# Constants beside VectorE's turnings of inverses and a reordering around the gated delta rule of a two-layer image tower

## The chip, the cores and the metric

The kernel runs as one program on the 8 cores of one Trainium2 chip, two dies of four cores. Each core works on 4 of the 32 images. The metric is the device time of the slowest core in microseconds; before the change three runs gave a median of 593.01 us (591.09 to 593.48).

## What is computed

Each image becomes a 256 x 256 map of edge strengths (a Scharr filter on its gray values), which is then treated as 256 tokens of 256 channels. Two layers follow, each with an attention and a feed-forward part behind a layer norm. The change lies in the attention of the second layer, a delta rule over 16 heads of 16 channels:

```
q, k, v = silu(short_conv(x @ W*.T)); beta = sigmoid(x @ Wb.T); q, k = l2norm(q), l2norm(k)
def step(S, inp):
    q_t, k_t, v_t, b_t = inp
    v_new = (v_t - einsum('bhd,bhdm->bhm', k_t, S)) * b_t[..., None]
    S = S + einsum('bhd,bhm->bhdm', k_t, v_new)
    o_t = einsum('bhd,bhdm->bhm', q_t, S)
    return (S, o_t)
o = o * rsqrt(mean(o * o, axis=-1) + eps) * o_norm_w;  out = o @ Wo.T
```

All is fp32. The last part is a mixture of 8 experts, which is computed for every token.

## The kernel before, in words

Three stages follow each other: `front` (filter, first layer, projections of the second), `delta_rule` and `back` (experts). In `delta_rule` the 256 tokens of an image are cut into 8 chunks of 32. For each chunk and head a 32 x 32 unit lower triangular matrix is inverted by substitution, 31 steps, each a multiplication and a subtraction over 128 lanes (lines 1528 and 1533). VectorE does image 0 (its slots 0 to 30) and then images 2 and 3 together (slots 31 to 61); GpSimd does image 1. The inverse Y then gives W = Y (beta k) and V = Y (beta v), and a scan over chunks carries the state S.

**Image 0's inverse** stands in PSUM. ScalarE copies it out (`y_out`, line 1764), SP stores it (line 1550) and loads it back as four diagonal blocks of a wide matrix (`place`, line 1559). GpSimd's inverse of image 1 takes the same way through SP. Those of images 2 and 3 are turned by VectorE (`turn_lanes`, line 1635, command L) and copied into blocks by ScalarE (`blocks`, line 1760, command b).

**Scores.** In the first part TensorE computes 32 groups of products of q and k, in the order of images 2, 3, 0, 1 (`scores`, line 1858), numbered m = 0 to 31. ScalarE copies each out (`qk_out`, line 1747) and puts one key head for image 0 or 1 behind each of m = 7 to 22 (line 1739). GpSimd masks them (line 1598). `FIRST_PE` and `FIRST_ACT` say behind which m the products of W and V of images 0 and 1, and the turning T of V to tokens, stand in the queues of TensorE and ScalarE. The odd heads of W and V are added by VectorE (`odd_heads`, line 1640) when ScalarE has copied the even ones (line 1771); `FIRST_DVE` says behind which slot of the substitution.

**The scan** of images 0 and 1 has 14 half steps, 0 to 13. An even one is an update on TensorE (line 1930, behind a clearing product at line 1926 in half step 0) and a masked new state on VectorE (line 1668). An odd one is a prediction on TensorE (line 1912, the product of W and the state) and a new u on VectorE (line 1663). Half steps 0 to 3 stand behind VectorE's slots 56, 57, 58 and 60 (`SCAN_AMONG`); the others stand behind the substitution. `BESIDE` is written by hand: for each half step, separated by commas, it names what each engine does behind that half step's own work. W20 is the first of four parts of W of image 2 (TensorE), w2 its even and odd heads (ScalarE and VectorE), T2 and t2 the turning and the copy of V (TensorE and VectorE, lines 1901 and 1652), O04 the carried part of image 0's output (line 1945), which reads the last new u. Each engine takes the commands that it knows, in this order.

**y1** stands for one product of constants (line 2006), 128x256, whose result is read by nobody; y4 for four. In `FIRST_PE`, z4 and z2 are four and two of the same behind image 1's V and T.

W of image 0 waits for the loads of the wide inverse, V for VectorE's odd heads of W, T for the odd heads of V; W of image 1 waits for its own loads and for the copied V of image 0.

Of the kernel before, what the change touches and what calls it, by code (L numbers as in the profile page):

```python
# [6 lines left out]
T = 256  # L7
# [56 lines left out]
def tower(nc, x, scharr, taps, ident, causal, first, parity, place, same_head, head_sum, w_qkv, b_qkv, w_out, b_out,  # L64
# [5 lines left out]
    with ExitStack() as ctx:  # L70
# [12 lines left out]
        for n in ("a", "b"):  # L83
            for i in range(2):
# [20 lines left out]
        loads = Loads(small, experts, ctx.enter_context(nc.semaphore("expert_stage_loaded")),  # L105
                      ctx.enter_context(nc.semaphore("expert_weights_loaded")))
        delta_rule(nc, NB, shared, banks, path, lead, wide, wo_h2, loads)
        middle.close()
        back(nc, NB, shared, tiles, lead, loads, h_dram, out)
# [1251 lines left out]
def delta_rule(nc, NB, shared, banks, path, lead, wide, wo_h2, loads):  # L1361
# [13 lines left out]
    with ExitStack() as ctx:  # L1375
# [85 lines left out]
        def place_of(i):  # L1461
# [6 lines left out]


        IN_ORDER = (2, 3, 0, 1)  # L1470
        FIRST_PE = {23: [("W", 0)], 25: [("V", 0)], 27: [("T", 0)], 30: [("W", 1)],
                    31: [("V", 1), ("z", 4), ("T", 1), ("z", 2)]}
        FIRST_ACT = {23: [("w", 0)], 25: [("v", 0)], 27: [("t", 0)], 30: [("w", 1)], 31: [("v", 1), ("t", 1)]}
        FIRST_DVE = {43: ("w", 0), 46: ("v", 0), 51: ("w", 1), 53: ("v", 1)}
        SCAN_AMONG = {56: 0, 57: 1, 58: 2, 60: 3}

        BESIDE = ("y1,y1,y1,L2 b2 y1,L3 b3 y1,y1,W20 W21,W22 W23,V20 V21 w2,V22 V23 W30,v2 W31 W32,T2 W33 V30,t2 w3 V31 V32 V33,v3 T3 O04 t3",
                  "O00,O01,O02,O03,O14 O10 e0,O11 K0,O12 n0,O13,q0 y1,e1 R0,K1 r0 n1,y1,q1 y1,R1 r1")
        LAST = "m0 O24 O20 O21 O22 O23 e2 P0 a0 K2 O34 O30 O31 O32 O33 n2 q2 e3 l0 K3 R2 X0 r2 x0 n3 q3 R3 r3"

        def works(text):
            return [("y", int(w[1:])) if w[0] == "y" else (w[0], *(int(i) for i in w[1:])) for w in text.split()]
# [3 lines left out]
        for p in range(NB // 2):  # L1486
            for step, beside in enumerate(BESIDE[p].split(",")):
                REST += [("s", p, step)] + works(beside)
# [24 lines left out]
        def multiply(eng, unit, n, i):  # L1513

            entries, row, _, prod = parts(n, i)
            if i == 0:
                eng.wait_ge(s_lk[n], 16 * QUADS)
                if n == 0:
                    eng.wait_ge(s_one, 2)
                elif n == ON_POOL:  # L1520
                    eng.wait_ge(s_eye, 4)
                else:
                    eng.wait_ge(s_lk[n + 1], 16 * QUADS)
                    eng.wait_ge(s_inv[0], 2 * STEPS)
                    eng.wait_ge(s_y, Y_IN[NB - 1])
            else:
                eng.wait_ge(s_inv[n], 2 * i)
            unit.tensor_tensor(prod, row, entries, ALU.mult).then_inc(s_inv[n], 1)

        def subtract(eng, unit, n, i):  # L1530
            _, _, behind, prod = parts(n, i)
            eng.wait_ge(s_inv[n], 2 * i + 1)
            unit.tensor_tensor(behind, behind, prod, ALU.subtract).then_inc(s_inv[n], 1)
# [89 lines left out]
        def _(dve):  # L1623
# [80 lines left out]
            def normed(n):  # L1704
# [15 lines left out]
                       14: (path.kk_out, dve, 3, kk), 16: (path.weigh, dve, 3)}  # L1720
            between.update({slot: (DO[what], n) for slot, (what, n) in FIRST_DVE.items()})
            for slot in range(2 * STEPS):
# [11 lines left out]
        def _(sc):  # L1734
            A = nc.scalar.activation

            def keys_one_head(n, heads, done=None):
                for h in heads:
                    last = A(k_head[n][:, :, h, :], k[n], ACT.Copy, scale=head_sum[:, h:h + 1])  # L1739
                if done is not None:  # L1740
                    last.then_inc(done, 1)

            def qk_out(n, i):
                m = number(n, i)
                c, a, h = place_of(i)
                sc.wait_ge(s_g, m + 1)
                A(mq[n][:, a, c * HB + h:c * HB + h + GH, :], bank_of(m)[:, :].rearrange("p (h t) -> p h t", h=GH),
                  ACT.Copy).then_inc(s_qk, 1)

            def y_in(n):  # L1750
                sc.wait_ge(s_eye, 2)
                sc.wait_ge(path.s_akv if n == 2 else path.s_kk, NB)
                A(in_psum[n], one[:, :, :].rearrange("p s t -> p (s t)"), ACT.Copy).then_inc(s_y, 1)
# [8 lines left out]
            def y_out(n):  # L1762
                sc.wait_ge(s_inv[n], 2 * STEPS)
                A(stored_from[n].rearrange("p s t -> p (s t)"), in_psum[n], ACT.Copy).then_inc(s_y, 1)
# [61 lines left out]
            for m in range(1, NB * GROUPS):  # L1826
                qk_out(IN_ORDER[m // GROUPS], m % GROUPS)
                if m in (GROUPS, GROUPS + 1):
                    y_in(m - GROUPS + 2)
                if m == 14:  # L1830
                    y_out(0)
                done, head = divmod(m + 1, GROUPS)
                if done in (1, 2):
                    if head == 0:
                        sc.wait_ge(s_g, done * GROUPS)
                    keys_one_head(done - 1, (head,), s_again if head == HB - 1 else None)
                for what, n in FIRST_ACT.get(m, ()):
                    DO[what](n)
# [5 lines left out]
        def _(pe):  # L1844
            mm, tr = nc.tensor.matmul, nc.tensor.transpose

            def scores(n, i):
                m = number(n, i)
                c, a, h = place_of(i)
                half = slice(a * P, (a + 1) * P)  # L1850
                if i == 0 and n < 2:
                    pe.wait_ge(s_again, n + 1)
                if m == ALONE + 1:
                    pe.wait_ge(path.s_sums, NB)
                elif m:
                    pe.wait_ge(s_qk, m - 1 if m > ALONE else m)
                for j in range(GH):
                    last = mm(bank_of(m)[:, j * P:(j + 1) * P], k_head[n][:, c, h + j, half], q[n][:, c, half],  # L1858
                              start=True, stop=True)
                last.then_inc(s_g, 1)  # L1860
# [159 lines left out]
            for m in range(1, NB * GROUPS):  # L2020
                scores(IN_ORDER[m // GROUPS], m % GROUPS)
                for what, n in FIRST_PE.get(m, ()):
                    if what == "T":
# [361 lines left out]
```

## Time and profile before

| | |
|---|---|
| median of three runs | 593.01 us |
| profiled execution | 593.72 us |
| span of its slowest core (core 3) | 591.9 us |
| spans of the eight cores | 581.4 to 591.9 us |
| TensorE busy on core 3 | 522.0 us (88%) |
| VectorE, ScalarE, GpSimd busy | 350.5, 197.2, 170.7 us |
| `delta_rule` on core 3 | from about 304 to about 461 us |

The rows below are of core 3 where nothing else is said. In a timeline row the columns are: start, duration, engine, line, operation, what is written and read, shape, how many records, and in brackets the engine's idle time before it and what ended that. A matmul in fp32 leaves two records. The granted clock is 1.00 at 2.4 GHz and 0.50 at 1.2 GHz.

### The profile page before, as it was taken

What the parts mean: (1) busy time and instruction counts of PE and PEld (TensorE: products, weight loads), DVE (VectorE), ACT (ScalarE), POOL (GpSimd) and SP (SyncE); (2) the same over time, 40 slices, a digit from 0 to 9 for tenths busy, and PEclk for the clock granted to TensorE, in tenths of its full rate; (3) what the DMA queues carried; (4) which work ended last, traced back from release to release, by engine and by line L of the source; (5) the groups of instructions that cost most, each with busy time, mean ns of one, the idle gap of its engine ahead of it and who ended that gap; (6) DMA issues with size and microseconds to landing.
All of it is one profiled execution on the core that took longest, in us unless ns stands there. A gap on an engine that the chain in (4) does not pass through costs nothing. (4 is left out here: it accounts for less than half of the span.)

```text
span 591.9 us, 9461 instructions; the slowest of 8 cores (581.4 to 591.9 us)
## 1 busy us (share of the span) xinstructions
PE 522.0 (88%) x3862; PEld 409.0 (69%) x3862; DVE 350.5 (59%) x774; ACT 197.2 (33%) x310; POOL 170.7 (29%) x196
## 2 busy tenths in 40 slices
PE   9999977989998878787958888998995999999997
PEld 7776645656665646555746788677764888888885
DVE  6143587655598647938799989844455433334422
ACT  0024312612351252243655875061123222222221
POOL 0110100114422711231547889980000210201000
PEclk9998699989999988997968979969998899999999
DMA  5702000200000000000134634002600100000000
GB/s 147 182 0 56 2 0 1 56 1 19 1 2 1 19 0 2 19 0 1 55 47 96 112 73 108 1 2 83 204 1 2 35 1 18 19 18 2 19 0 18
DMA packets 43836, 21.02 MB, mean 36 GB/s; under 512 B 30591, under 2 KB 42385, under 8 KB 43793
## 3 DMA queue, kind: packets, MB, share of 16 engines
q1 hardware_dynamic: 43572, 20.36, 13.6%
q8 instruction: 30, 0.49, 0.3%
q10 hardware_dynamic: 221, 0.06, 0.1%
q14 instruction: 13, 0.11, 0.1%
HBM read 15.17 MB, written 5.24 MB: 34 GB/s over the span
## 5 line engine op out<-in xcount | busy, mean ns | idle before, releaser
L54 POOL TENSOR_TENSOR idle_pool<-idle_pool 1x1 f32<-1x1 f32 x14 | 4.8, 342 | 204.3 <-DVE ln_mv L784 202.6
L2281 PE MATMUL m_pH<-lanes_then_lead_in,head_then_expert_weights 128*128 128x256 f32 x256 | 62.9, 390 | 0.0
L2290 PE MATMUL m_pY<-head_then_expert_weights,m_hid 128*128 128x256 f32 x256 | 60.3, 379 | 0.0
L2185 DVE SCALAR_TENSOR_TENSOR m_acc<-m_pY,m_gate,m_acc 128x256 f32<-128x256 f32 x56 | 24.5, 479 | 59.7 <-PE m_pY L2290 59.7
L2226 ACT ACTIVATE m_hid<-m_pH,m_bi 128x256 f32<-128x256 f32 x64 | 26.8, 470 | 82.7 <-PE m_pH L2281 82.7
L2281 PEld LDWEIGHTS m_pH<-lanes_then_lead_in,head_then_expert_weights 128*128 128x128 f32 x256 | 48.8, 195 | 7.7 <-issue 1.3
L2290 PEld LDWEIGHTS m_pY<-head_then_expert_weights,m_hid 128*128 128x128 f32 x256 | 48.4, 190 | 6.5
L818 DVE TENSOR_TENSOR att<-p_ab,causal 128x768 f32<-128x768 f32 x32 | 30.4, 951 | 27.0 <-PE p_ab L1200 26.8
L1598 POOL TENSOR_TENSOR d_qk_causal<-d_qk_causal,causal 128x512 f32<-128x512 f32 x32 | 39.4, 1287 | 0.0
L1200 PE MATMUL p_ab<-feats 64*128 64x256 f32 (+1 forms) x256 | 30.3, 356 | 7.1 <-DVE att L818 7.1
L1200 PEld LDWEIGHTS p_ab<-feats 64*128 64x128 f32 x256 | 22.5, 190 | 18.2 <-DVE att L818 9.4
L1135 PE MATMUL p_c<-idle_pe 128*128 128x256 f32 x120 | 30.2, 393 | 0.0
L54 POOL TENSOR_TENSOR m_idle_pool<-m_idle_pool 1x1 f32<-1x1 f32 x4 | 0.7, 182 | 98.9 <-DVE m_mv L382 98.9
L1040 ACT ACTIVATE fsq<-p_ab,sqscale 128x1024 f32<-128x1024 f32 x16 | 17.8, 1114 | 34.0 <-PE p_ab L1181 34.0
L1135 PE MATMUL p_ab<-idle_pe 128*128 128x256 f32 x96 | 25.4, 426 | 0.0
L1168 PE MATMUL p_pair<-gray,band 66*64 66x256 f32 x192 | 24.9, 414 | 0.0
L1135 PEld LDWEIGHTS p_c<-idle_pe 128*128 128x128 f32 x120 | 21.5, 189 | 4.2
L1135 PEld LDWEIGHTS p_ab<-idle_pe 128*128 128x128 f32 x96 | 20.4, 217 | 5.6 <-issue 2.4
L902 DVE SCALAR_TENSOR_TENSOR yc<-raw,cwh,yc 128x256 f32<-128x256 f32 x54 | 24.1, 514 | 0.0
L1181 PE MATMUL p_ab<-qk_then_one_head,omblk 32*128 32x256 f32 x128 | 21.0, 451 | 3.2 <-ACT fexp L1041 3.2
L1334 PE MATMUL p_pair<-xT,w 128*128 128x256 f32 x96 | 22.9, 388 | 0.9 <-ACT xT L1101 0.7
L1858 PE MATMUL p_d<-qkv_of_images,head_then_expert_weights 128*128 128x128 f32 x128 | 19.5, 300 | 3.6 <-ACT head_then_expert_weights L1739 2.7
(292 smaller groups left out, 1086.2 us busy)
## 6 DMA issues: line engine op xcount, KB each, us to landing
head_then_expert_weights<-in_w_in SPq DMA_DIRECT2D x1, 2048.0 KB, 10.5
head_then_expert_weights<-in_w_dn SPq DMA_DIRECT2D x1, 2048.0 KB, 16.3
xin<-in_x SPq DMA_DIRECT2D x12, 132.0 KB
xin<-in_x SPq DMA_DIRECT2D x24, 65.0 KB
scr_lanes_k<-d_kk_of_chunks SPq DMA_DIRECT2D x3, 512.0 KB, 4.1
scr_h<-h SPq DMA_DIRECT2D x4, 256.0 KB, 2.2
lanes_then_lead_in<-scr_lanes_k SPq DMA_DIRECT2D x8, 128.0 KB, 3.5
d_squares<-scr_lanes_k SPq DMA_DIRECT2D x8, 128.0 KB, 3.5
```

The lines of the kernel that those rows point to most:

```text
L818: nc.vector.tensor_tensor(att[:, w % 2, :, :], psc[:, :, 0:T + P], causal[:, :].unsqueeze(1).to_broadcast([P, 2, T + P]), ALU.mult).then_i ...
L902: last = nc.vector.scalar_tensor_tensor(yc[:, o, :], raw[:, o, k:k + T], cwh[:, o, k:k + 1], yc[:, o, :], ALU.mult, ALU.add)
L1135: mm(dst, idle_pe[:, T:T + P], idle_pe[:, 0:T], start=True, stop=True)
L1168: last = mm(pf[j * TR:(j + 1) * TR, f, i * C:(i + 1) * C], band[:, dx, f, :], gray[:, 2 * i + j, dx:dx + C], start=(dx == 0), stop=(dx == 2))
L1181: last = mm(pfe[:, i, k * T:(k + 1) * T], omblk[rows, k, :, :], qkT[rows, 2 * which + k, :], start=True, stop=True)
L1200: last = mm(psc[:, i, cols], feats[rows, 1, PAIR_OF[w], keys], feats[rows, 0, PAIR_OF[w], queries], start=True, stop=True)
L1334: last = mm(pf[:, r % 2, o * T:(o + 1) * T], w1[:, k, (2 * r + o) * P:(2 * r + o + 1) * P], xT3[:, k, :], start=(k == 0), stop=(k == CT - 1))
L1598: TT(heads, heads, causal[:, 0:P].unsqueeze(1).to_broadcast([P, GH, P]), ALU.mult).then_inc(s_mq, 1)
L2185: last = nc.vector.scalar_tensor_tensor(acc[:, t, :], pY[e % 2][:, t, :], gate[parity][:, t, e:e + 1], (acc if e else h3[parity])[:, t, :] ...
L2226: last = A(hid[:, e % 2, c, :], pH[e % 2][:, c, :], ACT.Gelu_apprx_tanh, bias=bi[:, e, c:c + 1])
L2281: last = mm(pH[e % 2][:, f, :], wi[:, e, c, f * P:(f + 1) * P], xT[parity][:, c, :], start=(c == 0), stop=(c == CT - 1))
L2290: last = mm(pY[e % 2][:, t, :], hid[:, e % 2, c, t * P:(t + 1) * P], wd[:, e, c, :], start=(c == 0), stop=(c == CT - 1))
```

## The change

The products of image 0's W, V and T move from behind scores 23, 25 and 27 to behind 24, 26 and 28, on TensorE and ScalarE; VectorE's odd heads of W and V of image 0 move one slot back each. The copy of image 0's inverse out of PSUM moves from behind score 14 to behind score 16. Half steps 3 and 4 of the first scan get four products of constants in place of one each. The odd heads of image 3's V (v3) move from half step 13 to the end of half step 12, which on VectorE is ahead of the last new u of images 0 and 1; on ScalarE their even half keeps its place.

```diff
--- before.py
+++ after.py
@@ -1468,13 +1468,13 @@
 
 
         IN_ORDER = (2, 3, 0, 1)
-        FIRST_PE = {23: [("W", 0)], 25: [("V", 0)], 27: [("T", 0)], 30: [("W", 1)],
+        FIRST_PE = {24: [("W", 0)], 26: [("V", 0)], 28: [("T", 0)], 30: [("W", 1)],
                     31: [("V", 1), ("z", 4), ("T", 1), ("z", 2)]}
-        FIRST_ACT = {23: [("w", 0)], 25: [("v", 0)], 27: [("t", 0)], 30: [("w", 1)], 31: [("v", 1), ("t", 1)]}
-        FIRST_DVE = {43: ("w", 0), 46: ("v", 0), 51: ("w", 1), 53: ("v", 1)}
+        FIRST_ACT = {24: [("w", 0)], 26: [("v", 0)], 28: [("t", 0)], 30: [("w", 1)], 31: [("v", 1), ("t", 1)]}
+        FIRST_DVE = {44: ("w", 0), 47: ("v", 0), 51: ("w", 1), 53: ("v", 1)}
         SCAN_AMONG = {56: 0, 57: 1, 58: 2, 60: 3}
 
-        BESIDE = ("y1,y1,y1,L2 b2 y1,L3 b3 y1,y1,W20 W21,W22 W23,V20 V21 w2,V22 V23 W30,v2 W31 W32,T2 W33 V30,t2 w3 V31 V32 V33,v3 T3 O04 t3",
+        BESIDE = ("y1,y1,y1,L2 b2 y4,L3 b3 y4,y1,W20 W21,W22 W23,V20 V21 w2,V22 V23 W30,v2 W31 W32,T2 W33 V30,t2 w3 V31 V32 V33 v3,T3 O04 t3",
                   "O00,O01,O02,O03,O14 O10 e0,O11 K0,O12 n0,O13,q0 y1,e1 R0,K1 r0 n1,y1,q1 y1,R1 r1")
         LAST = "m0 O24 O20 O21 O22 O23 e2 P0 a0 K2 O34 O30 O31 O32 O33 n2 q2 e3 l0 K3 R2 X0 r2 x0 n3 q3 R3 r3"
 
@@ -1827,7 +1827,7 @@
                 qk_out(IN_ORDER[m // GROUPS], m % GROUPS)
                 if m in (GROUPS, GROUPS + 1):
                     y_in(m - GROUPS + 2)
-                if m == 14:
+                if m == 16:
                     y_out(0)
                 done, head = divmod(m + 1, GROUPS)
                 if done in (1, 2):
```

## Rows read from the trace of the kernel before

**Rows 1.** Cores 1, 3, 7: span, mean granted clock.

```profile
core 1: 589.2 us, clock 0.941
...
core 3: 591.9 us, clock 0.936
...
core 7: 590.1 us, clock 0.935
```

**Rows 2.** Windows, core 3 (window, length, busy by engine, clock, DMA).

```profile
374.36:381.92 7.56, 7.11 (x41) 4.77 (x40) 6.08 (x14) 0.00 (x0) 7.56 (x7) 1.00 0.00 0
...
384.00:385.90 1.90, 0.70 (x3) 0.30 (x2) 1.90 (x3) 0.49 (x1) 1.90 (x2) 1.00 0.00 0
385.90:396.10 10.20, 10.15 (x90) 7.94 (x90) 3.90 (x4) 7.95 (x8) 10.20 (x10) 0.51 0.01 2
```

**Rows 3.** Timeline of core 3, constants, turning, prediction, new u.

```profile
371.14 1.99 PE L2006 MATMUL p_c<-causal,ident 128*128 128x256 f32 x8
...
381.92 0.70 PE L2006 MATMUL p_pair<-causal,ident 128*128 128x256 f32 x2
...
382.92 1.15 PE L1930 MATMUL p_d<-qkv_of_images,g_k_tok 32*128 32x128 f32 x8 [0.29 <-DVE qkv_of_images L1663]
...
383.42 1.96 DVE L1635 STREAM_TRANSPOSE d_squares<-p_ab 128x1024 f32<-128x1024 f32 x1
...
385.95 1.81 PE L1912 MATMUL p_c<-d_state,qkv_of_images 128*32 128x128 f32 x8 [1.25 <-DVE d_state L1668]
...
387.79 0.69 DVE L1663 TENSOR_TENSOR qkv_of_images<-qkv_of_images,p_c 32x512 f32<-32x512 f32 x1
```

**Rows 4.** Timeline of core 1, turning, prediction, copy of image 2's V.

```profile
385.43 1.96 DVE L1635 STREAM_TRANSPOSE d_squares<-p_ab 128x1024 f32<-128x1024 f32 x1
...
387.96 1.06 PE L1912 MATMUL p_c<-d_state,qkv_of_images 128*32 128x128 f32 x8 [1.25 <-DVE d_state L1668]
...
405.35 0.68 DVE L1652 COPY qkv_of_images<-p_ab 128x512 f32<-128x512 f32 x1
```

**Rows 5.** VectorE, core 3: copy of V; core 7: turning and copy.

```profile
406.99 0.68 DVE L1652 COPY qkv_of_images<-p_ab 128x512 f32<-128x512 f32 x1
...
384.16 1.95 DVE L1635 STREAM_TRANSPOSE d_squares<-p_ab 128x1024 f32<-128x1024 f32 x1
...
406.17 0.68 DVE L1652 COPY qkv_of_images<-p_ab 128x512 f32<-128x512 f32 x1
```

**Rows 6.** Timeline of core 3, copy of the inverse, scores, W, its odd heads.

```profile
340.70 1.02 ACT L1764 ACTIVATE lanes_then_lead_in<-p_pair 128x1024 f32<-128x1024 f32 x1 [1.14 <-DVE p_pair L1533]
...
342.38 2.08 PE L1858 MATMUL p_d<-qkv_of_images,head_then_expert_weights 128*128 128x128 f32 x8 [2.71 <-ACT head_then_expert_weights L1739]
...
353.12 2.03 PE L1887 MATMUL p_pair<-d_inverse_wide,g_ak_and_bv 128*32 128x128 f32 x64
...
355.91 0.75 DVE L1640 SCALAR_TENSOR_TENSOR qkv_of_images<-p_pair,parity,qkv_of_images 128x512 f32<-128x512 f32 x1 [1.27 <-ACT qkv_of_images L1771]
```

**Rows 7.** Loads of image 0's wide inverse on SP's queue, core 3.

```profile
L1559 SPq DMA_DIRECT2D d_inverse_wide<-scr_lanes_y x4: 338/598/689, 344.9 to 346.6; - x4
...
DMA to landing us min/median/max: 2.6/3.5/4.2
```

**Rows 8.** VectorE of core 1, odd heads of image 0's W.

```profile
357.94 0.75 DVE L1640 SCALAR_TENSOR_TENSOR qkv_of_images<-p_pair,parity,qkv_of_images 128x512 f32<-128x512 f32 x1 [0.24 <-ACT qkv_of_images L1771]
```

**Rows 9.** VectorE of core 3, odd heads of image 0's V, image 1's W.

```profile
360.80 0.74 DVE L1640 SCALAR_TENSOR_TENSOR d_kk_of_chunks<-p_pair,parity,d_kk_of_chunks 128x512 f32<-128x512 f32 x1
...
368.39 0.74 DVE L1640 SCALAR_TENSOR_TENSOR qkv_of_images<-p_pair,parity,qkv_of_images 128x512 f32<-128x512 f32 x1
```

**Rows 10.** Timeline of core 3, last new u, odd heads, next update.

```profile
408.76 0.69 DVE L1663 TENSOR_TENSOR qkv_of_images<-qkv_of_images,p_c 32x512 f32<-32x512 f32 x1 [0.43 <-PE p_c L1912]
...
409.48 0.75 DVE L1640 SCALAR_TENSOR_TENSOR d_kk_of_chunks<-p_pair,parity,d_kk_of_chunks 128x512 f32<-128x512 f32 x1
...
411.77 1.12 PE L1926 MATMUL p_ab<-d_inverse_wide,g_k_tok 32*128 32x512 f32 x2
```

## The prediction

> **What bounds the kernel now.** I read the spans of the cores first, since the time is that of the slowest. It is core 3 with 591.9 us; core 7 has 590.1 and core 1 has 589.2 [rows 1]. So a saving on core 3 alone is worth 2.7 us at most, until core 1 is the slowest. The profiled execution took 593.72 us, 1.82 above its slowest span and 0.71 above the median of the runs, 593.01.
>
> Next come the windows of core 3 around VectorE's two turnings (line 1635). From 374.36 to 381.92 TensorE is busy 7.11 of 7.56 us at a granted clock of 1.00, which is 2.4 GHz. From 384.00 to 385.90 it is busy 0.70 of 1.90. From 385.90 to 396.10 the clock is 0.51, so nearly all of it at 1.2 GHz [rows 2]. The timeline shows why it was idle: the new state must wait behind the first turning of 1.96 us, so the next prediction (line 1912) starts only at 385.95, after 1.25 idle, and takes 1.81 us [rows 3]. On core 1 the same instruction, after the same gap, takes 1.06 [rows 4]: there the clock did not fall. What it costs is the time from the start of the first turning to the copy of image 2's V (line 1652): core 1 needs 405.35 - 385.43 = 19.92 us [rows 4], core 3 needs 406.99 - 383.42 = 23.57, core 7 needs 406.17 - 384.16 = 22.01 [rows 5]. The fall costs core 3 3.65 us, core 7 2.09, core 1 nothing.
>
> Before that VectorE is the bound: its substitution runs without a pause from 340.7 on, except where it waits for W and V. Behind the copy the recurrence is a chain between TensorE and VectorE, and the end is all TensorE, so what is won by the copy stays won.
>
> **The constants beside the turnings.** Two commands y1 become y4, six more products of 128x256. One such product takes 0.70 us (two records), four at 371.14 take 1.99 (eight records) [rows 3], so each further one costs 0.43 and three cost 1.29. In step 3 the four start where the one does, at 381.92, and hold TensorE to about 383.65; the update (line 1930) that starts at 382.92 now starts 0.7 later and ends near 384.8 [rows 3]. Its reader, the new state, stands behind the turning that ends at 385.38, so this costs nothing. In step 4 the four run from there to about 386.5, so the prediction starts 0.55 later than 385.95. At 2.4 GHz it ends at 386.5 + 1.06 = 387.56, and its reader is the new u at 387.79, which stands behind the second turning [rows 3, 4]. The cover left is 0.2 us. If it is gone, each further tenth is on the path. What the constants cost is thus 0; what they bring, if they hold the clock, is 3.65 on core 3, 2.09 on core 7, 0 on core 1. The bounds are nothing and these numbers; I take them in full, because the busy stretch ahead of the gap kept its clock [rows 2] and the gap is what is filled.
>
> Against this stands a rule. The Trainium skill, "TensorE: Matmul & The Clock Gate", section "Loop structure matters more than you think", has it that VectorE's copying of a result between bursts of matmuls does not cost TensorE its clock, and that a long wait for a DMA does. By it the fall has another cause and the constants bring nothing; it is the first rival below.
>
> **Image 0's inverse, W and V.** ScalarE copies the inverse out (line 1764) two products later. Now it waits for VectorE and starts at 340.70; TensorE is idle for 2.71 us behind it and goes on at 342.38, where eight records take 2.08 us [rows 6], as at the low clock. After the change two pairs of a key head and a copied score pass first, which is 2.2 us of ScalarE's work less the 1.14 that it waits for now [rows 6]; so the copy ends about 1.15 us later (an estimate), without a wait, and TensorE's stall becomes its 1.02 us. The later copy also moves the store and the four loads of the wide inverse on SP's queue. They are issued from 344.9 to 346.6 and land within 4.2 us, by 350.8 at the latest [rows 7]; 1.15 later is 352.0. W starts at 353.12 now [rows 6], and would be reached near 350.8, so it may wait for the load, and still begins sooner. VectorE reads W at 355.91 after a wait that is 1.27 us on core 3 and 0.24 on core 1 [rows 6, 8]. Three substitution steps stand between that row and V's at 360.80 [rows 6, 9], (4.89 - 0.68)/3 = 1.40 us each. Without its wait VectorE would be there at 354.64, and one step later at 356.04. From W's start to the end of that wait it is 2.79 us (353.12 to 355.91), so W must start by 353.25, and it does even if the load lands at 352.0. The wait goes: 1.27 on core 3, 0.24 on core 1. What is late next is image 1's W: VectorE comes to V at 360.93 and the turning of V follows, but only two products of scores, not three, stand between it and image 1's W, so that W starts some 0.7 sooner than now. VectorE takes it at 368.39 with no wait now [rows 9], and 1.27 sooner it would still find it, or miss it by 0.1; its loads hang on GpSimd's substitution, which the change does not touch. I take 1.2 for core 3, between 0 (the loads are late) and 1.27, and 0 for core 7.
>
> **Odd heads of image 3's V.** Now new u runs at 408.76, the odd heads at 409.48, and the next update starts at 411.77 [rows 10]. After the change the heads come first, 0.72 sooner, as soon as their even half is there; new u ends about 0.6 later, near 410.1. It is read by the products of the carried state, which TensorE reaches behind the turning of V anyway, near 410.1. So the update moves by 0.6 us at most and by 0 at least (if those products become the last wait). I take 0.6, since turn and copy of V are 1.3 us that start 0.72 sooner. It holds on every core.
>
> **The sum**, against the profiled execution: core 3: 591.9 - 3.65 - 1.2 - 0.6 = 586.45. Core 7: 590.1 - 2.09 - 0.6 = 587.4. Core 1: 589.2 - 0.24 - 0.6 = 588.35, and it is now the slowest. 588.35 + 1.82 = 590.2 us. From the copy to the end core 1 took 183.85 us, core 7 183.9, but core 3 184.9 [rows 1, 4, 5]; part of such a loss will fall on the late core in another execution, so I add 0.3: **590.5 us**, 0.4% under the median.
>
> **The rivals.** First, the clock falls all the same (the page's rule, or another gap). For it speaks that five of eight cores fell and three did not, at the same gap. Core 3 keeps its 3.65: 590.1 + 1.82 = 591.9 us. Chance 0.18.
>
> Second, a new stall ahead of image 0's V. It waits for VectorE's odd heads of W, which end no sooner than 356.04 + 0.75 = 356.8, while TensorE may be through with W (2.03 us from 351 on) and two products of scores by 354.5: up to 2.3 us idle. An idle time of 2.71 had the low clock behind it [rows 6]. If that comes here, V takes 2 us more and the scores up to 1.7 more; 2 of these 3.7 us are covered by VectorE's three steps, and it waits up to 1.7: 588.35 + 1.7 + 1.82 = 591.9 us. Against it speaks that the stall is shorter and falls between dense products. Chance 0.14.
>
> Third, slower. If TensorE is already at 1.2 GHz when the constants of step 3 begin, four of them take 3.4 us in place of 1.7, twice, and the update and prediction among them also double: 381.92 + 3.4 + 2.1 + 3.4 + 1.8 = 392.5 for the prediction's end where new u now starts at 387.79, so 4.7 lost, and about half of core 3's 3.65 behind it. On core 1: 588.35 + 4.7 + 1.8 + 1.82 = 596.7 us. It decides only if a late core comes into step 3 at the low clock; the stretch up to 381.92 has 1.00 [rows 2]. Chance 0.05.
>
> **The numbers.** The forecast has 0.63. Its own values run from 588.5 to 591.5, since the late core differs from run to run. The range reaches over the first two rivals, with 1.3 for the spread that the runs before show (591.09 to 593.48), and leaves out the third: 588.2 to 593.2. A measurement of this kernel tells 0.5%, about 3 us, from no change; faster by more means below 590.04. That is somewhat under the forecast, and takes 0.38 (0.36 of the forecast's 0.63, the rest from the rivals). Slower by more takes 0.04, from the third rival. The same: 0.58.
>
> **What would show it.** In the windows after the first turning every core should have a granted clock near 1.00, the prediction there should take 1.06 us, and turning to copy 19.9 us on all cores. VectorE's wait for image 0's W should be gone, and the update at the end of the first scan 0.6 us sooner. It is wrong if a core shows 0.5 behind the turnings, or if image 1's W is waited for on core 1.

## The result, and the profile after

The kernel after the change takes 590.70 us in the median, the kernel before 593.01 (11 runs of each). The ratio is 0.9954 with a 95% interval of 0.9937 to 0.9971: a gain of 2.3 to 2.7 us, 0.46%. Some executions of most kernels here, between 599 and 659 us, have several cores at a lower granted clock; the ratios leave them out. The profiled execution took 588.52 us.

Its spans (span and mean granted clock; cores 1, 3 and 6):

```profile
core 1: 584.1 us, clock 0.944
...
core 3: 586.0 us, clock 0.943
...
core 6: 586.3 us, clock 0.944
```

The slowest core now needs 586.3 us where it was 591.9 [rows 1], and the eight lie between 584.1 and 586.3. Averaged over the cores the span is 585.09 us, before it was 587.68, so 2.59 less. Taking the same marks on every core, this divides into:

| Stretch, mean of 8 cores (us) | before | after | difference |
|---|---|---|---|
| start to VectorE's first step on images 2 and 3 | 339.47 | 339.88 | +0.41 |
| that step to the first turning (line 1635) | 42.27 | 41.51 | -0.76 |
| first turning to the copy of image 2's V (line 1652) | 21.20 | 19.95 | -1.25 |
| that copy to the next update (line 1926) | 4.78 | 4.32 | -0.46 |
| that update to the end | 179.96 | 179.43 | -0.53 |

Three stretches are where the change lies. The first row lies ahead of all of it and the last behind it; what they gave and took nearly cancels.

**Around the turnings.** The windows of core 6, the slowest, on the stretch of [rows 2] (window, length, busy time of TensorE's products, its weight loads, VectorE, ScalarE, GpSimd, SyncE's queue left out, then the granted clock, DMA share, GB/s):

```profile
382.00:384.00 2.00, 2.00 (x13) 1.58 (x12) 1.90 (x4) 0.00 (x0) 2.00 (x2) 1.00 0.00 0
384.00:386.00 2.00, 2.00 (x12) 1.58 (x10) 2.00 (x3) 1.21 (x2) 2.00 (x3) 1.00 0.00 0
386.00:396.00 10.00, 9.84 (x185) 8.60 (x186) 5.29 (x7) 7.97 (x9) 10.00 (x9) 1.00 0.01 3
```

The clock is 1.00 throughout, where core 3 had 0.51 behind the turning, and TensorE is busy 2.00 of 2.00 in both windows in which it used to stand. The timeline of the same core shows what fills them, to be held against [rows 3, 4]:

```profile
381.26 1.99 PE L2006 MATMUL p_pair<-causal,ident 128*128 128x256 f32 x8
...
382.76 1.98 DVE L1635 STREAM_TRANSPOSE d_squares<-p_ab 128x1024 f32<-128x1024 f32 x1
...
383.19 1.15 PE L1930 MATMUL p_d<-qkv_of_images,g_k_tok 32*128 32x128 f32 x8
...
384.27 1.99 PE L2006 MATMUL p_pair<-causal,ident 128*128 128x256 f32 x8
...
386.19 1.06 PE L1912 MATMUL p_c<-d_state,qkv_of_images 128*32 128x128 f32 x8
...
387.29 0.69 DVE L1663 TENSOR_TENSOR qkv_of_images<-qkv_of_images,p_c 32x512 f32<-32x512 f32 x1 [0.19 <-PE p_c L1912]
```

The constants at 384.27 (x8, 1.99) run up to the prediction (line 1912) at 386.19, which takes 1.06 as on core 1 before, not 1.81; it does so on all eight cores. VectorE's new u now waits 0.19 for it, and 0.16 to 0.19 on all cores. From turning to copy it is 402.71 - 382.76 = 19.95 us, and 19.94 to 19.95 on all eight cores; before, three had 19.92 and five had 20.30 to 23.58.

**Image 0's inverse and W.** Timeline of core 6, to be held against [rows 6]:

```profile
341.93 1.16 PE L1858 MATMUL p_d<-qkv_of_images,head_then_expert_weights 128*128 128x128 f32 x8 [0.55 <-ACT head_then_expert_weights L1739]
...
343.62 1.02 ACT L1764 ACTIVATE lanes_then_lead_in<-p_pair 128x1024 f32<-128x1024 f32 x1
...
345.78 1.16 PE L1858 MATMUL p_c<-qkv_of_images,head_then_expert_weights 128*128 128x128 f32 x8 [0.85 <-ACT d_qk_causal L1747]
...
351.88 1.16 PE L1858 MATMUL p_d<-qkv_of_images,head_then_expert_weights 128*128 128x128 f32 x8 [0.55 <-ACT head_then_expert_weights L1739]
...
353.16 2.03 PE L1887 MATMUL p_pair<-d_inverse_wide,g_ak_and_bv 128*32 128x128 f32 x64
...
356.70 0.74 DVE L1640 SCALAR_TENSOR_TENSOR qkv_of_images<-p_pair,parity,qkv_of_images 128x512 f32<-128x512 f32 x1
```

The inverse is copied at 343.62 without a wait. TensorE's one stall of 2.71 is now three, of 0.55, 0.85 and 0.55, and scores behind them take 1.16, not 2.08. VectorE finds W at 356.70 with no wait; so do all cores but core 5 (0.22). In the mean of the cores this wait was 0.59 us before and is 0.03 now. Image 1's W is another matter. On VectorE of core 0, the odd heads of image 0's W and then of image 1's:

```profile
354.15 0.74 DVE L1640 SCALAR_TENSOR_TENSOR qkv_of_images<-p_pair,parity,qkv_of_images 128x512 f32<-128x512 f32 x1
...
365.79 0.75 DVE L1640 SCALAR_TENSOR_TENSOR qkv_of_images<-p_pair,parity,qkv_of_images 128x512 f32<-128x512 f32 x1 [0.53 <-ACT qkv_of_images L1771]
```

Image 1's W is waited for 0.53 here, 0.64 on core 2 and 0.74 on core 3, where nothing was on those cores before [rows 9]. But before the change it was waited for too, 1.48, 0.22 and 1.12 us on cores 5, 6 and 7, where nothing is now: in the mean 0.35 before and 0.24 after. So it did not come in place of the other wait. Of the 0.76 us of this stretch, 0.56 are image 0's W and 0.11 image 1's.

**The end of the first scan.** Timeline of core 6, against [rows 10]:

```profile
402.71 0.68 DVE L1652 COPY qkv_of_images<-p_ab 128x512 f32<-128x512 f32 x1
...
404.35 0.75 DVE L1640 SCALAR_TENSOR_TENSOR d_kk_of_chunks<-p_pair,parity,d_kk_of_chunks 128x512 f32<-128x512 f32 x1 [0.30 <-ACT d_kk_of_chunks L1771]
405.13 0.69 DVE L1663 TENSOR_TENSOR qkv_of_images<-qkv_of_images,p_c 32x512 f32<-32x512 f32 x1
...
405.97 1.13 PE L1945 MATMUL p_pair<-qkv_of_images,lanes_then_lead_in 128*128 128x128 f32 x8 [0.16 <-DVE qkv_of_images L1663]
...
407.03 1.12 PE L1926 MATMUL p_ab<-d_inverse_wide,g_k_tok 32*128 32x512 f32 x2
```

The odd heads of image 3's V (404.35) stand ahead of the new u (405.13), and the update comes 4.32 us behind the copy of V (before 4.78, on core 3 411.77 - 406.99 [rows 5, 10]).

### The profile page after: what moved, and what is told of

Its sections match the earlier page's. It is cut to its first block and busy times, and to the rows that moved or that the text cites. A ratio compares the mean times of both kernels' runs of the same rounds, so it can differ in the third digit from the quotient of the medians.

```text
span 586.3 us, 9485 instructions; the slowest of 8 cores (584.1 to 586.3 us)
## 1 busy us (share of the span) xinstructions
PE 519.9 (89%) x3874; PEld 406.9 (69%) x3874; DVE 350.9 (60%) x774; ACT 196.8 (34%) x310; POOL 170.8 (29%) x196
## 5 line engine op out<-in xcount | busy, mean ns | idle before, releaser
L1334 PE MATMUL p_pair<-xT,w 128*128 128x256 f32 x96 | 24.6, 409 | 0.9 <-ACT xT L1101 0.7
L1215 PE MATMUL p_c<-att,vv 128*32 128x128 f32 x384 | 13.8, 277 | 9.9 <-DVE att L818 9.8
```

The costliest lines, as they stand in the source:

```text
L1334: last = mm(pf[:, r % 2, o * T:(o + 1) * T], w1[:, k, (2 * r + o) * P:(2 * r + o + 1) * P], xT3[:, k, :], start=(k == 0), stop=(k == CT - 1))
```

## The experiments

Each is given by its edit, against the kernel before or after. The marks are those of the table above. Each ratio is to the kernel before in the same round of runs: its median was 592.70 us for a1 to a4, 593.25 for b1, b2, b5 and c1, and 594.84, on another chip, for b3, b4, c2 and d1.

**The constants alone** (before, with this edit):

```diff
-        BESIDE = ("y1,y1,y1,L2 b2 y1,L3 b3 y1,
+        BESIDE = ("y1,y1,y1,L2 b2 y4,L3 b3 y4,
```

> The kernel before with the four constants in half steps 3 and 4 alone. If the idle time beside the turnings is what brings the clock down, every core shows a granted clock near 1.00 for the 12 us behind the first turning, the first turning to the copy of image 2's V is 19.95 us on every core (in the kernel before 19.9 to 23.6), and the time falls by 1.5 to 2.5 us. If the clock falls for another reason (the rule on VectorE's copies), some cores still show 0.5 there and 22 us or more, and the time is that of before.

591.63 us, ratio 0.9978 [0.9956, 0.9999]. From turning to copy all eight cores need 19.95 to 19.96 us; the clock falls on no core behind the turnings. The other two stretches stay as they were (42.04 and 4.78). The constants do this by themselves; the two places were not tried one without the other.

**The odd heads of image 3's V alone** (before, with `V33,v3 T3` made `V33 v3,T3`):

> The kernel before with the odd heads of image 3's V ahead of the last new u, alone. From the copy of image 2's V to the next update (line 1926) it takes 4.32 us in place of 4.78 on every core, and the time falls by about 0.5 us. If the products of the carried state were the bound, nothing would be won.

593.71 us, ratio 1.0009 [0.9982, 1.0036]. The copy is followed by the update after 4.32 us on every core, so the step acts on its own; with y1 left in place, seven of eight cores fell again (20.40 to 22.15 from turning to copy). 0.46 us is under what this comparison resolves, and the time shows nothing of it.

**Image 0's inverse, W and V alone** (before, with these edits, and `FIRST_ACT` changed like `FIRST_PE`):

```diff
-        FIRST_PE = {23: [("W", 0)], 25: [("V", 0)], 27: [("T", 0)],
+        FIRST_PE = {24: [("W", 0)], 26: [("V", 0)], 28: [("T", 0)],
...
-        FIRST_DVE = {43: ("w", 0), 46: ("v", 0),
+        FIRST_DVE = {44: ("w", 0), 47: ("v", 0),
...
-                if m == 14:
+                if m == 16:
```

> The kernel before with image 0's inverse, W, V and T moved, alone. From VectorE's first step on images 2 and 3 to the first turning it takes 41.2 to 42.0 us in place of 41.5 to 43.0, and the time falls by 0 to 1 us, since the clock still falls beside the turnings on most cores. If the shift mattered more than the constants, it would fall by 2 us.

591.17 us, ratio 0.9975 [0.9945, 1.0006]. From first step to turning it is 41.47 us, 0.80 less than before, as in the full change. Only two of eight cores fell behind the turnings, with y1 still there: whether a core falls is not the same from one kernel to the next, and eight cores of one execution are few. By its ratio this step alone is about as good as the constants, but its interval holds 1.

**The pause at the end filled too.** An idle time of 3.55 us is left on TensorE at the end of `delta_rule`, and all cores run at 0.50 behind it. Windows of TensorE on core 6 of the kernel after (window, length, busy, granted clock, DMA share, GB/s), and the product that ends the pause:

```profile
448.00:450.00 2.00, 0.00 (x0) 1.00 0.00 0
450.00:452.00 2.00, 0.66 (x4) 0.97 0.00 0
...
454.00:456.00 2.00, 2.00 (x6) 0.50 0.26 82
```

```profile
450.54 0.66 PE L1976 MATMUL p_ab<-ident,d_squares 128*128 128x128 f32 x4 [3.55 <-DVE d_squares L1689]
```

The edit puts thirteen products into the gaps of that stretch (after, with this edit, the start of the line left out; `y3`, `y8` and `y2` are three, eight and two of them):

```diff
-        ... n2 q2 e3 l0 K3 R2 X0 r2 x0 n3 q3 R3 r3"
+        ... n2 q2 e3 l0 y3 K3 R2 X0 y8 r2 x0 n3 q3 R3 y2 r3"
```

> The changed kernel with constants at the end of the delta rule too: three ahead of the turning of image 3's output, eight behind the last turning of x, two behind the last turning of the output. In the changed kernel TensorE is idle for 3.5 us ahead of that last turning and the clock is 0.50 for about 8 us behind it, on every core. If idle time beside VectorE brings the clock down here too, that stretch is at 1.00 and the time falls by 2 to 4 us against the changed kernel, to 587 to 589. If the fall there has another cause, or the constants delay the last turning, it stays at 590.5 or rises by up to 1 us.

612.03 us in the median of 7 runs; one had 587.77, the other six 610.47 to 613.23. The clock did hold, and cores 0 to 3 of the profiled execution have spans of 580.7 to 583.1. Cores 4 to 7 have 606.1 to 608.7. TensorE of core 0, then of core 4:

```profile
452.00:456.00 4.00, 4.00 (x20) 1.00 0.04 12
480.00:500.00 20.00, 20.00 (x97) 1.00 0.09 27
```

```profile
452.00:456.00 4.00, 4.00 (x21) 1.00 0.08 27
456.00:460.00 4.00, 4.00 (x19) 0.94 0.00 0
460.00:464.00 4.00, 4.00 (x18) 0.81 0.22 66
480.00:500.00 20.00, 20.00 (x79) 0.81 0.04 15
```

Core 4 goes from 1.00 to 0.94 to 0.81 and stays at 0.81 in the dense products of `back`: 79 records in 20 us where core 0 has 97. That is 25 us lost for 3 gained: from the update to the end cores 0 to 3 need 176.3 us, the others 201.6 to 202.2, and in the kernel after it was 179.4. Of the six long executions two had cores 4 to 7 at the longer span, one had cores 0, 1, 6 and 7, and three had one pair of neighbours.

**One product in each place again** (after, with `y4` back to `y1`, all else kept):

> The changed kernel with one constant each in half steps 3 and 4, as before; the rest of the change stays. If the constants keep the clock up, some cores show 0.5 behind the turnings again and take 20.3 to 23.6 us from the first turning to the copy of image 2's V, and the time is 1 to 2 us above that of the changed kernel (591.5 to 592.5). If the earlier start of the scan alone kept it up, all cores show 19.9 and the time is that of the changed kernel.

592.26 us in the median, ratio 0.9974 [0.9955, 0.9993]: without its constants the change keeps about as much as either part alone. Of the six cores that ran undisturbed four fell (21.57 to 23.58 us from turning to copy), two had 19.93. The other two cores of that execution ran at 0.81 for most of the time from 320 to 452 us and are not counted.

**No product at all** (after, with `L2 b2 y4,L3 b3 y4` made `L2 b2,L3 b3`):

> The changed kernel with no constant at all in half steps 3 and 4. By the theory of the idle time the clock falls on most or all of the eight cores there, five or more (before: five), with 22 to 24 us from turning to copy. If the clock falls for another reason, it is as many as before or none.

592.58 us in one run. All eight cores fell, 22.14 to 23.33 us from turning to copy, behind an idle time of 1.82 to 1.87 us. Core 3 in the windows around the turnings (columns as for core 6 above):

```profile
382.00:384.00 2.00, 1.15 (x8) 0.96 (x8) 1.90 (x4) 0.00 (x0) 2.00 (x2) 1.00 0.00 0
384.00:385.70 1.70, 0.00 (x0) 0.00 (x0) 1.70 (x3) 0.52 (x1) 1.70 (x3) 1.00 0.00 0
385.70:388.00 2.30, 2.21 (x10) 1.29 (x10) 2.27 (x2) 2.25 (x3) 2.30 (x2) 0.71 0.00 0
388.00:396.00 8.00, 7.67 (x97) 6.82 (x101) 1.79 (x4) 6.37 (x7) 8.00 (x8) 0.66 0.01 2
```

and in the timeline, the second turning, the prediction and the copy:

```profile
385.59 1.96 DVE L1635 STREAM_TRANSPOSE d_squares<-p_ab 128x1024 f32<-128x1024 f32 x1
...
385.72 1.06 PE L1912 MATMUL p_c<-d_state,qkv_of_images 128*32 128x128 f32 x8 [1.86 <-DVE d_state L1668]
...
405.43 0.68 DVE L1652 COPY qkv_of_images<-p_ab 128x512 f32<-128x512 f32 x1
```

TensorE stands for 1.86 us, keeps 1.00 while it stands, and has 0.71 and 0.66 behind it. So the fall came behind this idle time and not ahead of it.

**Eight in the second place** (after, with `L2 b2 y4,L3 b3 y8`):

> The changed kernel with eight constants in half step 4 in place of four: 1.7 us more of TensorE's time. With four, VectorE already waits 0.17 us for the prediction there, so the cover is gone and all of it shows: 21.65 us from turning to copy in place of 19.95, at a clock of 1.00, and 1.5 us more in the time, 592. If the cover were larger, less.

593.79 us, ratio 1.0003 [0.9978, 1.0027]; 21.67 to 21.68 us from turning to copy on all cores, at clock 1.00. Core 0, the constants of both places without a gap, the prediction, the new u:

```profile
381.55 3.72 PE L2006 MATMUL p_pair<-causal,ident 128*128 128x256 f32 x16
...
385.20 1.06 PE L1912 MATMUL p_c<-d_state,qkv_of_images 128*32 128x128 f32 x8
...
386.30 0.69 DVE L1663 TENSOR_TENSOR qkv_of_images<-qkv_of_images,p_c 32x512 f32<-32x512 f32 x1 [1.90 <-PE p_c L1912]
```

The new u waits 1.90 for the prediction, where it waits 0.17 with four. So four more products, 1.73 us, lie on the path in full: the cover ends at four, and the products beyond it cost as much as a middling fall (0.4 to 3.65 us on the cores of the kernel before). The time is 0.49 points of ratio above that of the kernel after, 2.9 us give or take 1.8, in which the 1.73 lie.

**The inverse later, W and V where they were** (before, with `m == 16` only):

> The kernel before with only the copy of image 0's inverse two products later. If the wait for the odd heads of W (0.2 to 1.3 us before) came from TensorE's stall behind that copy, it is gone or smaller, and the 42.3 us (mean of cores) from VectorE's first step on images 2 and 3 to the first turning fall by up to 0.4. If the later loads of the inverse are the bound, W starts with a wait for them and the odd heads wait 1 us or more on every core.

591.71 us in one run, from which no gain or loss can be told. From first step to turning the cores need 41.19 to 44.71 us, 42.75 in the mean, 0.5 more than before. TensorE and VectorE of core 1, W and its odd heads:

```profile
352.04 2.02 PE L1887 MATMUL p_pair<-d_inverse_wide,g_ak_and_bv 128*32 128x128 f32 x64 [2.55 <-DMA d_inverse_wide<-scr_lanes_y]
...
354.84 0.75 DVE L1640 SCALAR_TENSOR_TENSOR qkv_of_images<-p_pair,parity,qkv_of_images 128x512 f32<-128x512 f32 x1 [2.17 <-ACT qkv_of_images L1771]
```

W is reached before its loads have landed, stands 2.55, and VectorE waits 2.17. On all eight cores W stood 1.21 to 2.55 us for its loads, before on none. VectorE's wait for image 0's W is 0.56 us in the mean of the cores, before it was 0.59: nothing is won. The 0.5 more of the stretch belongs to image 1's W, for which cores 3 and 4 waited 2.85 and 3.43 us in this one execution.

**W and V later, the inverse where it was** (before, with the three tables `FIRST_PE`, `FIRST_ACT` and `FIRST_DVE` only):

> The kernel before with W, V, T and their odd heads one or two products later, the copy of the inverse where it was. The wait for the odd heads of W is gone, since VectorE asks 1.4 us later and W starts 0.9 to 1.1 later. From the first step on images 2 and 3 to the first turning it takes 41.5 to 42.3 us. If it is as long as before, the copy's place is what counted.

616.36 us as the median of two runs, 593.97 and 638.75, of which the first is to be compared. Core 3, the copy of the inverse, the scores behind it, the odd heads of W:

```profile
341.17 1.02 ACT L1764 ACTIVATE lanes_then_lead_in<-p_pair 128x1024 f32<-128x1024 f32 x1 [0.58 <-DVE p_pair L1533]
...
342.86 2.07 PE L1858 MATMUL p_d<-qkv_of_images,head_then_expert_weights 128*128 128x128 f32 x8 [2.15 <-ACT head_then_expert_weights L1739]
...
357.11 0.75 DVE L1640 SCALAR_TENSOR_TENSOR qkv_of_images<-p_pair,parity,qkv_of_images 128x512 f32<-128x512 f32 x1 [0.53 <-ACT qkv_of_images L1771]
```

The stall of TensorE is still 2.15 (up to 2.86 on other cores) with slow scores behind it, W comes later still, and VectorE waits 0.44 to 1.49 on most cores. From first step to turning it is 41.97 us in the mean. VectorE's wait for image 0's W is 0.62 us in the mean, no less than before; that the stretch is 0.3 shorter comes from image 1's W, waited for 0.04 us in the mean where it was 0.35.

So each half alone leaves the wait for image 0's W as it was (0.56 and 0.62 us). The nine profiles that have both halves show 0.00 to 0.03; the three with neither (before, a1, a2) show 0.26 to 0.59. The later inverse removes the stall, and the later W gives its loads their time: with both, W stands for them 0.58 us at most. The wait for image 1's W goes from 0.17 to 0.79 us in the mean in the nine profiles, 0.35 to 0.72 in the three, and most of the spread of the stretch comes with it. The stretch has means of 41.41 to 42.08 us with both halves and 42.04 to 42.41 with neither, on average 0.6 less.

**Four constants in the pause at the end** (after, with `R2 X0 y4 r2`):

> The changed kernel with four constants behind the last turning of x, in place of the eight, three and two of the kernel that filled all of the end. That one kept the clock at 1.00 up to 456 us and then four cores went to a granted clock of 0.81 for the rest and took 25 us more. If that comes from the pause that was filled, four constants leave 1.8 us of it: the clock falls to 0.5 for a shorter time or not at all, no die goes to 0.81 more often than in the kernel before, and the time is 588.5 to 590.5. If any constant here is too many, most executions take about 611.

591.55 us is the median of nine runs. Three of them took 649.58 to 658.55 us, with the four cores of one die at mean clocks of 0.78 to 0.84; the median of the other six is 589.60, their ratio 0.9946 [0.9920, 0.9973], no different from after. Of the kernel before, 3 of 25 runs of that round were long, up to 604.84 us; whether the constants make long runs more frequent cannot be told from nine. From the update to the end the cores need 177.82 to 179.49 us, 0.5 less than after in the mean. The clock still falls; core 0:

```profile
454.00:456.00 2.00, 1.04 (x5) 0.63 0.00 0
456.00:458.00 2.00, 2.00 (x7) 0.50 0.47 131
```

**Eight in the same place** (after, with `R2 X0 y8 r2`):

> The changed kernel with eight constants behind the last turning of x and nothing else at the end. With four there most executions stayed at the level of the changed kernel and the clock still fell; with eight, three and two it did not fall and four cores went to 0.81 in most executions. If the filled pause is what matters, eight alone hold the clock at 1.00 through 456 us, the stretch behind the first scan's end is 2.7 us shorter, and half or more of the executions take about 611. If the sum of the constants matters, the stretch is as short and few do.

588.57 us in the median of 5 runs (586.98 to 591.82), ratio to before 0.9904 [0.9871, 0.9937]. From the update to the end the cores need 176.09 to 178.72 us, after the change it was 178.98 to 180.16; the means differ by 2.5 us. TensorE of core 6, then of core 2:

```profile
448.00:450.00 2.00, 2.00 (x11) 1.00 0.00 0
450.00:452.00 2.00, 0.92 (x6) 1.00 0.00 0
...
454.00:456.00 2.00, 2.00 (x11) 1.00 0.26 91
...
460.00:575.00 115.00, 115.00 (x549) 1.00 0.04 12
```

```profile
462.00:464.00 2.00, 2.00 (x9) 0.81 0.00 0
```

Core 6 keeps 1.00 through `back`. Cores 1 and 3 still fell to 0.50 for a few microseconds, and cores 0 to 3 had a granted clock of 0.81 for about 5 us each, between 460 and 471 us. It did not last, and none of the five executions took 600 us or more, against the expectation of about 611 in half of them. It has the lowest median and ratio of the study; on the same chip d1 below has 592.55. What five executions cannot say is how often it would meet the lasting 0.81 that a4 met in six of seven.

**The odd heads of image 3's V back in their place** (after, with `V33,v3 T3`):

> The changed kernel with the odd heads of image 3's V behind the last new u again. From the copy of image 2's V to the next update it takes 4.78 us on every core in place of 4.32, and the time is 0.46 us above the changed kernel's, 591.0 to 591.5, which is less than the runs can tell.

592.55 us against 594.84 for the kernel before on that chip, ratio 0.9957 [0.9940, 0.9975]; the full change has 0.9954. The copy is followed by the update after 4.78 us on every core again. What this step brings to the time stays below what can be told. In this profile, too, all eight cores have a short stretch at 0.81 in `back`, about 5 us on cores 0 to 3 and 15.2 us on cores 4 to 7. Core 4:

```profile
470.00:484.00 14.00, 14.00 (x59) 0.81 0.00 1
```

## Why the prediction came out

The forecast was 590.5 us, the median is 590.7. That the two agree to 0.2 us is partly luck: three of the terms were off, and the core from which the last figure was worked out was not the slowest.

**The constants keep the clock: held.** The forecast took the full 3.65 and 2.09 us, on the ground that the busy stretch ahead kept its clock and the gap was what was filled. With four products in each place no core fell in any profile (after, a1, a4, c1, c2, d1, 48 cores). With one product 5 of 8 (before), 7 of 8 (a2), 2 of 8 (a3 and b3 each), 6 of 8 (b4) and 4 of 6 (b5) fell, 26 of 46; with none 8 of 8 (b1). So it is the idle time beside the turnings, and the first rival, that the clock falls all the same, is out. The Trainium skill ("TensorE: Matmul & The Clock Gate", section "Loop structure matters more than you think") has the next matmuls follow such a copy immediately. Here they followed after 1.25 us of idle time, and five of eight cores of the kernel before fell; the prediction carried the rule over to a case that has a gap.

**"The cover left is 0.2 us": missed, it was gone by 0.17 to 0.19.** The sum had four constants hold TensorE for 1.73 us (381.92 to 383.65), although its own terms, 0.70 for the first and 0.43 for each of three more, make 1.99. They held it for 1.93 (381.26 to 383.19) and 1.92 (384.27 to 386.19), so 0.4 more over the two. The prediction starts 3.43 us behind the start of the first turning, where the sum had 386.5 - 383.42 = 3.08. The new u is thereby 4.53 us behind that turning, before it was 4.37 [rows 3], 0.16 later. The copy of V is only 0.03 later (19.95 for 19.92 [rows 4]). The rest is taken up two half steps on: behind the turning, that new u's prediction starts at 7.24 us on core 1 before and at 7.26 on core 6 after, since on TensorE it stands behind parts of image 2's W, and its new u waits 1.17 us for it where it waited 1.29. b2 shows the price of more: its four further products cost their full 1.73.

**Image 0's inverse, W and V: the wait went, but two steps on the way missed.** The forecast said 1.2 for core 3 and 0 for core 7; the stretch gained 0.76 in the mean over cores (0.80 in a3), of which the wait for image 0's W is 0.56. The copy of the inverse was to end 1.15 us later; counted from VectorE's first step on images 2 and 3 it came 1.07 to 3.17 us later, 2.4 in the mean. And W was to begin sooner in spite of its loads: it begins 10.29 to 12.65 us behind that first step, where it was 11.10 to 12.25, sooner on cores 0, 3 and 4 and later on the other five. The wait went because VectorE, as the prediction had it, asks one substitution step later, at 15.13 us. "It would still find it, or miss it by 0.1" failed for image 1's W on three cores, by 0.5 to 0.7; that wait varies as much from one profile to the next with and without this move. That W stood 0.93 us for its loads on core 3; whether GpSimd's inverse or SP's queue makes them late was not tried.

**Image 3's V: mis-sized, 0.46 for 0.6.** The odd heads cannot start the full 0.72 sooner, as their even half on ScalarE comes 0.30 later (row at 404.35), and the products of the carried state now wait 0.16 for the new u (405.97).

**The sum.** The forecast of the slowest span was 588.65, with the 0.3 for a late core. The profile has 586.3, and the slowest spans of the ten comparable runs have 588.2 in the mean. That core 1 would be the slowest, at 588.35, is not borne out: it has 584.1, of which the change explains about 0.8; the rest lies in stretches that it does not touch. The profiled execution was a short one, 588.52 against the median of 590.70; taking the forecast against it alone would make it look 2 us too high. The ratios of the three parts add to -0.22, +0.09 and -0.25%, together -0.38%, and the whole measured -0.46%; the two differ by less than any of the intervals is wide. The interval of the constants alone just leaves out 1, those of the other two parts hold it; the whole is clear of it.

**The second rival**, a stall ahead of image 0's V with a fall behind it: the stall came, 0.32 us on core 6, 1.35 on core 0 and 1.63 on core 4, and no core's clock fell behind it. **The third**, four constants at the low clock: not seen: with four products in each place no profiled core had a prediction longer than 1.06 us.

## What to carry to other kernels

Look at the granted clock core by core behind each idle time of TensorE: where a few cores of eight fall at the same place, the slowest one sets the time, and a mean over cores hides it. Products that nobody reads can fill TensorE's idle time beside another engine's long operation, but only as many as its next reader is covered for; count it by that reader's wait. And when a step is moved later to clear a stall, its loads and its consumers must move with it: each half of the move here, done alone, left the wait as long as it was.

## What was not expected

Filling the whole pause at the end of `delta_rule` held the clock at 1.00 and then met a granted clock of 0.81 on part of the cores, for all of `back` (a4, six of seven executions, 25 us). With eight of its thirteen products in place of the pause (c2) it did not last, in five executions. Why the one and not the other stays open. A longer dense stretch on more cores at once is one reading, and it was only argued. The chip is a rival that was not tried: a4 ran on one and c2 on another.

The level itself is not made by the filling. The kernel before has it for 3.3 us on cores 4 and 5, b3 and b4 for 5 to 15 us on six cores each, c2 for 5 us on four and d1 for 5 to 15 us on all eight, each time between 460 and 485 us of the core's span, and two neighbouring cores have it for the same length. One of the twelve runs each of a1 and b2 (616.04 and 617.14 us) looks like those of a4, with one pair of cores at 611 to 615 us and a mean clock of 0.90 to 0.91. What a4 shows is how often it came and how long it stayed.

The Trainium skill ("TensorE: Matmul & The Clock Gate", Part 1) tells of a peak-current limit that takes a die to 13/16 of its clock, 0.81, once three of its cores run dense products. The 0.81 agrees. The rest agrees only in part: of the six long a4 executions two had all of cores 4 to 7 long, but one had only cores 0 and 1 (609.9 and 611.4 us, their neighbours 2 and 3 at 584.9 and 583.0) and two others only cores 4 and 5 or 6 and 7. And in the profile of the kernel after, TensorE of core 6 is busy 115.00 of 115.00 us from 460 to 575 at 1.00, and none of the eight cores shows 0.81 at all.

Which cores fall behind the turnings is not fixed by the instructions either: in the kernel before, five of eight cores did and three did not, behind the same gap of 1.24 to 1.25 us.
